# First attention: loads by batch, two raw buffers, score tiles in three PSUM places

### What is the reference?

```python
enc = (x - mean(x)) / sqrt(var(x) + eps)
Sim = (enc @ w1)[:, :, None] + (ctx @ w2)[:, None, :] + einsum('bid,bjd->bij', enc * w3, ctx) + b_sim[0]
A = softmax(Sim, axis=2)
hq = einsum('bij,bjd->bid', A, ctx)
Batt = softmax(max(Sim, axis=2), axis=1)
hc = einsum('bi,bid->bd', Batt, enc)[:, None, :]
x = x + concatenate([enc, hq, enc * hq, enc * hc], -1) @ W_qv + b_qv
# then experts, second attention, experts
```

### What was edited?

- The phases for loading and for the statistics are gone; both are done inside `attention0`. The first batch's rows of x (512 KB), the identity and epsilon columns of the constants and `w_sim` are asked for first, then the first transposed context in two halves, then the other rows of x; the statistics are taken for the first batch alone and, later, for the rest. The weights come after that.
- `raw` has two buffers, and each half of a load has a semaphore of its own.
- The low part of the second half of the first transposed context is made by VectorE, between normalising the rows and making `u`; before, GpSimd made both halves.
- The first batch's four score tiles go to `sc`, `av`, `ex` and `sc` again; later batches use `sc` alone as before.
- TensorE runs six matmuls of 512 columns, whose result is not used, before the first scores.
- The transposed rows are made once for a batch and kept in one of three `enc_t` buffers (ScalarE copies them); the term `enc @ w1` is made by VectorE (`own_scores`) in place of TensorE.
- The projection begins with the pieces that do not need `prod_t`. The loop over batches is written out.

```diff
...
+def stats_chain(nc, m, dve, stat, sqrt_done, cols=slice(0, T), steps=0, roots=1):
...
+        raw = [sb(f"raw{q}", [P, KD * M]) for q in range(2)]
...
-        enc_t = sb("enc_t", [P, KD, S])
+        enc_t = [sb(f"enc_t{q}", [P, KD, S]) for q in range(3)]
...
+        own = sb("own", [P, T])
...
+        def bank(b, t):
+
+            return (sc, av, ex, sc)[t] if b == 0 else sc
...
+                sp.dma_start(m.x[:, FIRST, :], dram["x"][0:S, :].rearrange("(t p) d -> p t d", p=P)).then_inc(s["x_in0"], 16)
+                sp.dma_start(m.const[:, 0:C_THR], dram["const"][:, 0:C_THR]).then_inc(s["head_in"], 16)
+                sp.dma_start(wsim[:], dram["w_sim"]).then_inc(s["wsim_in"], 16)
+                load(0)
+                sp.dma_start(m.x[:, REST, :], dram["x"][S:B * S, :].rearrange("(t p) d -> p t d", p=P)).then_inc(s["x_in1"], 16)
+                load(1)
+                sp.dma_start(m.const[:, C_THR:C_END], dram["const"][:, C_THR:C_END]).then_inc(s["const_in"], 16)
+                sp.dma_start(bsim[:], dram["b_sim"].partition_broadcast(P)).then_inc(s["w_in"], 16)
+                sp.dma_start(wrow[:], dram["w_row"].partition_broadcast(P)).then_inc(s["w_in"], 16)
+                sp.dma_start(bqv[:], dram["b_qv"].partition_broadcast(P)).then_inc(s["w_in"], 16)
+                load(2)
+                sp.dma_start(wqv[:], dram["W_qv"].rearrange("(c p) d -> p c d", p=P)).then_inc(s["w_in"], 16)
+                load(3)
+                sp.wait_ge(s["zero_ready"], 1)
+                for k in range(2):
+                    sp.dma_start(dram["ybuf"][k * ROWS:k * ROWS + T * P, :].rearrange("(t p) d -> p t d", p=P),
+                                 zero[:].unsqueeze(1).broadcast_to([P, T, D])).then_inc(s["ybuf_zero"], 16)
+                for n in range(4, 2 * B):
+                    load(n)
...
+                    if b or t == LAST:
+                        pe.wait_ge(s["exp_done"], b * TB + t if b else 1)
+                    elif t == 2:
+                        pe.wait_ge(s["enc_t_ready"], KD)
...
+                                           for k in range(KD)], bank(b, t)[:, hs], True, True)
...
+                    piece(0, True, False, of_hq)
                     pe.wait_ge(s["wenc_ready"], b + 1)
+                    piece(0, False, False, of_enc)
+                    piece(2, True, False, of_hq + of_enc)
                     pe.wait_ge(s["prod_ready"], b + 1)
-                    for t in range(TB):
-                        ts = slice(t * P, (t + 1) * P)
-                        parts = ([(hq_t[:, k, ts], wqv[:, KD + k, :]) for k in range(KD)]
-                                 + [(enc_t[:, k, ts], wenc[:, k, :]) for k in range(KD)]
-                                 + [(prod_t[:, k, ts], wqv[:, 2 * KD + k, :]) for k in range(KD)])
-                        for n, (lhs, rhs) in enumerate(parts):
-                            mm = nc.tensor.matmul(ex[:, t * D:(t + 1) * D], lhs, rhs, start=(n == 0), stop=(n == len(parts) - 1))
-                        if t % 2:
-                            mm.then_inc(s["proj_done"], 1)
-
-                def step(b, q, t, before, now, nxt):
-                    p = b - 1
+                    piece(0, False, True, of_prod)
+                    piece(1, True, True, of_hq + of_enc + of_prod).then_inc(s["proj_done"], 1)
+                    piece(2, False, True, of_prod)
+                    piece(3, True, True, of_hq + of_enc + of_prod).then_inc(s["proj_done"], 1)
...
+                pe.wait_ge(s["head_in"], 16)
+                pe.wait_ge(s["enc_ready"], TB)
+                turn_enc(0)
+                pe.wait_ge(s["raw_hi"], 1)
+                for _ in range(6):
+                    nc.tensor.matmul(tp[0][:], ct_hi[0][:, 0, 0:P], ct_hi[0][:, 0, 0:S], start=True, stop=True)
+
+                scores(0, 0)
+                scores(0, 1)
+                scores(0, 2)
+                turn(0)
+                scores(0, 3)
+                turn(1)
+                pe.wait_ge(s["enc_ready"], 2 * TB)
+                pe.wait_ge(s["exp_done"], 3)
+                turn_enc(1)
+                turn(2)
+                values(0, 0, 0)
+
+                for b in range(1, B + 1):
...
-                    if before and t == 1:
-
-                        pe.wait_ge(s["enc_t_ready"], p * KD + KD)
-                        for tile in range(TB):
-                            for k in range(KD):
-                                mm = nc.tensor.matmul(ex[:, tile:tile + 1], enc_t[:, k, tile * P:(tile + 1) * P],
-                                                      wsim[:, k:k + 1], start=(k == 0), stop=(k == KD - 1))
-                        mm.then_inc(s["a_done"], 1)
...
-                    if before and t == 0:
-
-                        pe.wait_ge(s["x_ready"], p * 2 + 2)
-                        pe.wait_ge(s["u_ready"], b * KD + KD if now else b * KD)
-                        turn_enc(1 - q, "enc_tp2")
...
+                def keep_enc(b, k, order):
+                    act.wait_ge(s["enc_tp"], b * KD + k + 1)
+                    if order:
+                        act.wait_ge(s["u_ready"], b * KD + k + 1)
+                    nc.scalar.activation(enc_t[b % 3][:, k, :], ex[:, k * 512:(k + 1) * 512], ACT.Copy).then_inc(s["enc_t_ready"], 1)
+
+                def u_high(b):
+                    keep_enc(b, 1, False)
                     for k in range(KD):
                         act.wait_ge(s["u_ready"], b * KD + k + 1)
-                        nc.scalar.activation(u_hi[q][:, k, :], u_t[:, k, :], ACT.Copy).then_inc(s["u_hi"], 1)
-
-                def step(b, q, t, before, now, nxt):
-                    p, g = b - 1, b * TB + t
-                    if before and t == LAST:
-                        act.wait_ge(s["av_done"], p + 1)
-                        nc.scalar.activation(hq_t[:, 0, :], av[0][:], ACT.Copy).then_inc(s["hq_a"], 1)
-                    if (before if t == 0 else now):
-                        tile = (t - 1) % TB
-                        for half, done in enumerate(("tp_lo", "tp_hi")):
-                            act.wait_ge(s[done], g)
-                            nc.scalar.activation(pt_hi[:, half * 4:half * 4 + 4, tile * P:(tile + 1) * P],
-                                                 tp[half][:].rearrange("p (j i) -> p j i", i=P), ACT.Copy).then_inc(s["pt_hi"], 1)
+                        nc.scalar.activation(u_hi[b % 2][:, k, :], u_t[:, k, :], ACT.Copy).then_inc(s["u_hi"], 1)
+                    keep_enc(b, 0, True)
...
+                act.wait_ge(s["head_in"], 16)
+                root(FIRST, 6)
+                split_high(0, ct_hi[0])
+                u_high(0)
+                split_high(1, cn_hi[0])
+                root(REST, 13)
+
+                exponential(0, 0)
+                exponential(0, 1)
+                high_parts(0)
+                exponential(0, 2)
+                split_high(2, ct_hi[1])
+                high_parts(1)
+                exponential(0, 3)
+                u_high(1)
+                high_parts(2)
+                act.wait_ge(s["const_in"], 16)
+                nc.scalar.activation(m.c16[:], m.const[:, C_ONES:C_END], ACT.Copy).then_inc(s["c16_ready"], 1)
...
+                def own_scores(b):
+
+                    for t in range(b * TB, (b + 1) * TB):
+                        dve.wait_ge(s["enc_ready"], t + 1)
+                        if t:
+                            dve.wait_ge(s["own_ready"], t)
+                        apart(m, dve)
+                        nc.vector.tensor_tensor_reduce(out=dot[:], in0=enc[b % 2][:, t % TB, :], in1=wrow[:], scale=1.0,
+                                                       scalar=0.0, op0=ALU.mult, op1=ALU.add,
+                                                       accum_out=own[:, t:t + 1]).then_inc(s["own_ready"], 1)
...
+                dve.wait_ge(s["x_in0"], 16)
+                for t in range(TB):
+                    nc.vector.bn_stats(m.bn[:, t, :], m.x[:, t, :]).then_inc(s["bn_done"], 1)
+                dve.wait_ge(s["bn_done"], TB)
+                stats_chain(nc, m, dve, s["stat"], s["sqrt_done"], FIRST, 0, 1)
+                norm_enc(0)
+                dve.wait_ge(s["raw_hi"], KD)
+                nc.vector.tensor_tensor(parts_of(ct_lo[0], 1), raw_of(0, 1), parts_of(ct_hi[0], 1),
+                                        ALU.subtract).then_inc(s["raw_lo_d"], 1)
+                dve.wait_ge(s["wsim_in"], 16)
+                make_u(0)
+                u_low(0)
+                dve.wait_ge(s["x_in1"], 16)
+                for t in range(TB, T):
+                    nc.vector.bn_stats(m.bn[:, t, :], m.x[:, t, :]).then_inc(s["bn_done"], 1)
+                dve.wait_ge(s["bn_done"], T)
+                stats_chain(nc, m, dve, s["stat"], s["sqrt_done"], REST, 7, 2)
+
+                maximum(0, 0)
+                maximum(0, 1)
+                invert(0, 0)
+                invert(0, 1)
+                maximum(0, 2)
+                norm_enc(1)
+                low_parts(0)
```

(136 more changed lines are left out.)

363 lines of the change are left out of this document (170 added, 193 removed).

### What did one profiled run look like?

How to read it: one execution, slowest core, us unless ns; L and a number is a source line. 1 busy time by engine, 2 the same in 40 slices (tenths; PEclk the granted TensorE clock), 3 DMA queues, 4 the chain that set the end, 5 groups by cost and what they waited for, 6 DMA issues and landing times. The chain is left out here.

```text
span 1078.5 us, 19681 instructions
## 1 busy us (share of the span) xinstructions
PE 911.1 (84%) x6248; PEld 804.9 (75%) x6249; DVE 624.1 (58%) x1368; ACT 511.2 (47%) x1097; POOL 421.2 (39%) x352
## 2 busy tenths in 40 slices
PE   0579989977699997058999989897778999999996
PEld 0468979866499996047778778786648999999995
DVE  2456354326655556847878878786755444444443
ACT  1243233115344443047768767664744555555552
POOL 0445243100255553063625536321032555555542
PEclk9989999986799999579999999999689999999998
DMA  5352110007466663530001100000965666666662
GB/s 176 93 181 79 37 42 2 1 1 249 132 215 228 231 232 105 162 131 11 30 21 43 37 20 21 1 26 21 319 233 179 197 198 195 195 199 200 207 193 34
DMA packets 67570, 131.46 MB, mean 122 GB/s; under 512 B 7824, under 2 KB 50192, under 8 KB 62384
## 3 DMA queue, kind: packets, MB, share of 16 engines
q1 hardware_dynamic: 55024, 110.13, 30.0%
q0 software_dynamic: 12480, 20.48, 8.1%
HBM read 108.95 MB, written 21.64 MB: 121 GB/s over the span
## 5 line engine op out<-in xcount | busy, mean ns | idle before, releaser
L1604 PEld LDWEIGHTS d_hps<-d_xg_t,d_xw 128*128 128x128 f32 x1248 | 149.2, 196 | 7.1 <-DVE d_xg_t L1786 5.7
L1604 PE MATMUL d_hps<-d_xg_t,d_xw 128*128 128x128 f32 x1248 | 149.8, 280 | 5.0 <-DVE d_xg_t L1786 5.0
L1513 ACT ACTIVATE x<-d_hps,b 128x128 f32<-128x128 f32 x312 | 89.0, 368 | 123.9 <-PE d_hps L1604 118.9
L683 POOL TENSOR_SCALAR c_prob<-c_prob,c_rinv 128x1024 f32<-128x1024 f32 x64 | 71.4, 1123 | 140.8 <-DVE c_rinv L1083 140.4
L1614 PE MATMUL d_yps<-d_w,d_hid_hi 128*128 x312 | 116.8, 406 | 2.3 <-DVE d_hid_lo L1795 2.3
L1439 POOL DMA_INDIRECT out_x<-d_y,d_take_slot x39 | 67.3, 1725 | 111.1 <-DVE d_y L1823 60.7
L1090 DVE TENSOR_TENSOR c_pt_lo<-c_tp,c_pt_hi 128x512 fp32r<-128x512 f32 x128 | 82.1, 683 | 5.0 <-ACT c_pt_hi L939 4.7
L1617 PE MATMUL d_yps<-d_w,d_hid_lo 128*128 x312 | 82.0, 283 | 0.0
L1076 DVE CUSTOM_DVE_ANT_0 c_prob<-c_sc,c_minf 128x1024 f32<-128x1024 f32 x64 | 75.6, 1219 | 8.4 <-PE c_sc L750 6.3
L1604 PEld LDWEIGHTS b_hps<-b_xg_t,b_w 128*128 128x128 f32 x624 | 76.6, 195 | 4.6 <-issue 2.4
L1604 PE MATMUL b_hps<-b_xg_t,b_w 128*128 128x128 f32 x624 | 78.4, 280 | 1.3 <-DVE b_xg_t L1783 0.7
(11 more groups left out here) (344 smaller groups left out, 2223.7 us busy)
## 6 DMA issues: line engine op xcount, KB each, us to landing
d_xw<-in_w SPq DMA_DIRECT2D x39, 1024.0 KB
b_w<-in_w SPq DMA_DIRECT2D x47, 512.0 KB, 7.5
d_w<-in_w SPq DMA_DIRECT2D x8, 1024.0 KB, 11.6
a_raw<-in_ctx_t SPq DMA_DIRECT2D x4, 1024.0 KB, 5.4
a_raw<-in_ctx SPq DMA_DIRECT2D x4, 1024.0 KB, 5.5
ybuf<-a_zero SPq DMA_DIRECT2D x2, 2048.0 KB, 14.2
b_ysum<-ybuf SPq DMA_DIRECT2D x8, 512.0 KB, 8.3
c_ctx_t<-in_ctx_t SPq DMA_DIRECT2D x14, 256.0 KB, 3.1
```

The costliest lines, as they stand in the source:

```text
L683: nc.gpsimd.tensor_scalar(prob[w][:], prob[w][:], rinv[:, w:w + 1], 1.0, ALU.mult, ALU.mult).then_inc(s["prob_ready"], 1)
L1513: op = nc.scalar.activation(hid[q][:, h * FH + c, :], src[:, c, :], ACT.Gelu_apprx_tanh, bias=b1[:, ds(e, 1), h * FH + c])
L1604: mm = nc.tensor.matmul(hps[j % 2][h][:, c * P:(c + 1) * P], w1[j % WL][:, k, at:at + P], xg_t[j % 2][:, k, :], start=(k == 0), stop=(k == ...
```

### How long did it take before?

| | us |
|---|---|
| median of 3 runs (lowest, highest) | 1081.75 (1077.28, 1081.97) |
| the profiled execution's own time | 1080.48 |
| its span in the trace | 1078.5 |
| TensorE busy in the span | 911.1 (84%) |
| VectorE busy | 624.1 (58%) |
| ScalarE busy | 511.2 (47%) |
| GpSimd busy | 421.2 (39%) |

### What did the forecast say?

The prediction took a serial chain until 33.5 us, then one score place, and TensorE from 64 us on, as limits of the first attention. 17 + 8 + 11.7 + 2 - 4 = about 35 us gave 1047 us, range 1036 to 1060.

### Faster or slower?

Change in run time: -3.3%.

The changed kernel takes 1045.47 us (median of 4 runs, 1044.77 to 1046.48) against 1081.86 us for the kernel before (1077.28 to 1082.20): ratio 0.9674, 95% interval [0.9646, 0.9702], so 3.3% or 36 us faster. The span of the profiled execution is 1042.9 us, its granted TensorE clock 0.935 on the mean, as before (0.934).

A forecast was written before the change was run, and what follows sets the result against it.

The forecast's parts named there:

- The start: Before the first scores: with x's first quarter near 5 us, they begin near 16.5 instead of 33.5, 17 us, all on the path.
- The first batch: First attention, first batch: with three score places most of the 10.2 us of TensorE idle time goes; 8 us counted.
- Removed TensorE work: First attention: w1 products (7.5 us) and four of seven transpose groups (4.2 us) go; 11.7 us, all where TensorE is the limit.
- 2 us of idle time won after the first batch: After 64 us: of 13.3 idle microseconds, 2 are won by earlier loads and the projection's reordering.
- VectorE's own scores: Added VectorE work in the first attention, said to fit in its idle half (78.8 busy of 176 us).
- 4 us taken back for a lower clock in denser work: First attention: 4 us lost to first-batch VectorE work ahead of maxima TensorE awaits, with a lower granted clock in denser work.
- The way to end slower: Later batches at clock 0.83 instead of 0.97 lose 27 us; with experts' phases too, about 1090 us; slower had chance 0.03.

### Why was the prediction right in its sum, and which steps failed?

The main cause of the 36 us is the start. The kernel before began its first scores at 33.54 us, after all of x, sixteen tiles of statistics and the last weight load; the changed kernel begins them at 17.45 us, 16.1 us sooner, which is nearly half of the whole gain. It passes one for one to the end: with the old order of loads, statistics and waits put back alone, the first scores came 18.0 us later than in the changed kernel (at 35.4), the next phase 18.1 us later, and the kernel took 1062.88 us, 17.4 more. The other gains are 8.2 us in the first batch and 10.9 us in the last stretch, behind batch 3's first scaling; the two periods between came out 0.7 us longer together.

- *The start, forecast at 17 us.* Measured 16.1 us. The first scores were forecast at 16.5 us. What was not reckoned with is that normalising four row tiles on VectorE takes 3.4 us instead of 1.4 while GpSimd makes a low part beside it: u was forecast near 12 us and began at 13.7.
- *The first batch, forecast at 8 us, as three score places take away most of the idle time.* Measured 8.2 us, but this is partly luck. Only 4.8 us are idle time (11.7 to 6.9); the other 3.4 are busy time of TensorE (30.3 to 26.9), at a granted clock of 0.95 instead of 0.88, where the forecast had a lower clock. Nor was the idle time that of the single place alone. The longest wait before, 5.8 us, was for an exponential that began 4.2 us late behind the next context's load, which could be asked for only when the single `raw` buffer was empty, at 47.5 us. No run puts the single buffer back alone, so how the 4.8 us divide between places and buffers stays open. With one place for the first batch and all else as changed, the kernel took 1055.85 us, 10.4 more, but there TensorE waited 6.3 us behind the other batches' statistics, which in the kernel before were taken in the start.
- *Removed TensorE work, forecast at 11.7 us, all in the stretch where TensorE is the limit.* With that work put on TensorE again the kernel took 1054.80 us, 9.3 more, and the next phase began 9.8 us later. The step holds, at a somewhat smaller size.
- *2 us of idle time won after the first batch, and VectorE's own scores (the term `enc @ w1`) free, as they fit in its idle half.* This is the step that failed. The two full batch periods, from one batch's first scaling to the next's, did not shrink (47.1 and 47.2 us before, 47.1 and 47.9 after), although TensorE was busy 3.1 and 0.8 us less in them. The four own scores stand ahead of the fourth maximum on VectorE and take 4.1 us, 1.9 of which are one that took 2.35 us instead of 0.43 beside GpSimd; behind that maximum come the exponential, u and the copy that frees the bank the projection writes to. TensorE waited 5.4 us there, twice, where it had waited 0.8 us before, and then ran 4 us at half clock. With the own scores moved behind u the wait was 2.5 us, the periods were 42.5 and 44.2 us and the kernel took 1039.92 us, 5.5 less; the part behind batch 1's first scaling, which that edit touches, was 7.0 us shorter. Busy share (78.8 of 176 us) said that VectorE had room; it did not say that it had room at that place of the order. The 2.5 us that were left of the wait were not taken apart.
- *4 us taken back for a lower clock in denser work.* This reason failed too. The clock did not fall with density: it was 0.95 in the first batch, against 0.88 before, and 1.00 in the last stretch, against 0.94. In the two middle periods it was 0.93, against 0.96 and 1.00 before, and fell there behind the two waits. That the own scores took back 5.5 to 7 us where 4 were booked for something else is luck.
- *The way to end slower*, a clock of 0.83 in the later batches and phases, did not come: 0.93, 0.93 and 1.00 in the last three stretches of the attention, and the rest of the program took 836.6 against 837.7 us.

So the sum, 17 + 8 + 11.7 + 2 - 4 = about 35 us, is near the 36 us that were measured, but from the first batch on the gain sits elsewhere than forecast. The last stretch, with the ends of two batches and without the long wait, is 10.9 us shorter: TensorE is busy 8.7 us less in it and idle 2.2 us less. Of the 8.7 us, 5.2 are removed work, as that work put back showed; the other 3.5 are left for the clock, 1.00 with and without that work and 0.94 in the kernel before.

Two other parts of the change bring nothing here. Making half of the first low part on VectorE fills 1.2 us in which it would wait for TensorE's transposes (1046.15 us with both halves on GpSimd, against 1045.47). The six unused matmuls make the first score tile 2.3 us faster, but the first maximum starts at 24.2 to 24.3 us either way, behind the statistics of the other batches (1045.00 us without them). What the two `raw` buffers and the new order of the projection bring was not measured alone.

### What carries over to other kernels?

When work moves to an engine with a low busy share, find its place in that engine's order and name what stands behind it: four cheap reductions ahead of one maximum took back 5.5 us of what removing TensorE's work had brought. A wait of the limiting engine costs its length and can cost a slow clock behind it (4 us at half clock behind each wait of 5.4 us here), so work that nobody needs yet belongs behind the chain that frees the limiting engine. A serial start, on the other hand, was worth its full length here: ask for the first batch's data first, and let nothing wait for loads or statistics that only later batches need.

### What did the runs show of the hardware?

- TensorE's granted clock fell to 0.5 (1.2 GHz) behind a wait of 5.4 us and stood there for the next 4 us, both times; behind one of 3.9 us in the first batch it fell too (0.64 from 44 to 48 us). Behind shorter waits it went both ways. With the own scores moved behind u, a wait of 2.5 us before the projection was followed by 1.00 the first time and by 0.69 the second; a wait of 2.4 us in the first batch was followed by 1.00 in the changed kernel and by 0.67 with the own scores moved, a kernel that is the same up to there. The Trainium skill, "TensorE: Matmul & The Clock Gate", section "HAM oscillation — how this bites in real kernels", tells of the same thing: a wait within a stream of matmuls makes the ones behind it start at the low clock. The waits of 3.9 and 5.4 us agree; those of 2.4 and 2.5 us did so only in part.
- In the kernel before, the clock also fell without a wait: from 188 to 192 us it was 0.57, right behind 1.9 us of products with a single column.
- A reduction of two SBUF operands on VectorE, 128x256, took 0.41 to 0.43 us alone and 2.35 us when it began beside a GpSimd product that ran from 69.93 to 72.36; it ended 0.3 us after it. Normalising four tiles took 1.4 us alone and 3.4 us beside GpSimd. Making u from PSUM took 0.81 us while GpSimd ran and 0.81 us when it did not. The Trainium skill, "SBUF — State Buffer", section "SBUF: two separate sides", says that VectorE and GpSimd share a pair of SBUF ports which one instruction holds to its end, for VectorE where it has two SBUF inputs or runs in a 2-port mode. These rows agree.
- In the first score tile, 512-column matmuls followed each other every 0.43 us without the six unused matmuls and every 0.23 us with them; at the program's level it made no difference (1045.00 and 1045.47 us).
